# The second expert stage in two passes over halves of the tokens, with weight rings of three

### What does this kernel compute?

```python
# layer 3: attention, q from the normed x, k = v = ctx_512, 32 query heads of size 8 over 8 key heads
x = x + tanh(g_xattn[1]) * attention(layernorm(x), ctx_512, ctx_512)
# layer 4
xf = layernorm(x)                                     # 1024 tokens x 256
s = sigmoid(xf @ Wr.T + br)                           # 32 experts
sg = s.reshape(T, 8, 4)
group_w = top_k(sg, 2)[0].sum(-1)                     # best 4 of 8 groups by the sum of two
idx = top_k(masked_to_the_best_groups, 6)[1]
w = 2.5 * s[idx] / s[idx].sum(-1)
gate = zeros(T, 32); gate[rows, idx] += w
for e in range(32):                                   # dense: every token through every expert
    acc += gate[:, e] * (square(relu(xf @ W1[e].T)) @ W2[e].T)      # 256 -> 128 -> 256
shared = square(relu(xf @ Ws1.T)) @ Ws2.T             # 256 -> 256 -> 256
x = x + tanh(g_ffn[1]) * (shared + acc)
```

### What was edited?

Layer 4 is taken in two passes: all 34 chunks over the first 512 tokens, then all 34 over the second 512. Unit u works on half u // 34 and chunk u % 34, so every chunk's weights are loaded, and split into high and low, twice. w_raw, w_hi and w_lo have three slots instead of two; cwB has two slots of 512 tokens (256 KB a load). The high part of the activations (act_hi) is made on ScalarE and no longer on VectorE; relu and square of the shared chunks move from ScalarE to VectorE. The routing of the first 512 tokens lies wholly inside attention, from step 45 of 64 on, with its weights written out at the end; that of the second 512 lies among units 2 to 23. The weight row of chunk 2 is loaded like the others, where it was spread by a matmul before. The output of the first pass is added and stored at the start of the second. The hardware loops over chunks are unrolled.

```diff
+NUNIT = 2 * NC1
+WRING = 3
...
-        w_hi = sb("w_hi", [P, 2, W1], F32R)
-        w_lo = sb("w_lo", [P, 2, W1], F32R)
-        cwB = sb("cwB", [P, 2, T])
+        w_hi = sb("w_hi", [P, WRING, W1], F32R)
+        w_lo = sb("w_lo", [P, WRING, W1], F32R)
+        cwB = sb("cwB", [P, 2, HALF])
...
-        w_raw = sb("w_raw", [P, 2, W1])
+        w_raw = sb("w_raw", [P, WRING, W1])
...
-        XBANK = [[0, 1, 4, 2], [0, 1, 6, 7]]
+        XBANK = [[0, 1, 4, 2], [7, 7, 6, 7]]
         LGBANK = (7, 7, 7, 3)
-        LTBANK = (0, 1)
-        CWB = (3, 2)
-        CWU = (3, 2)
+        LTBANK = (7, 3)
+        CWB = (3, 3)
...
-        D_STATS, D_APPLY, D_FLIP, D_LOGITS, D_STATS2, D_APPLY2, D_ROUTE = 4, 6, 8, 9, 9, 11, 10
+        F_STATS, F_APPLY, F_FLIP = {45: 0, 46: 1}, {47: 0, 48: 1}, {51: 0, 52: 1}
+        F_LOGITS, F_BACK, F_EXP, F_CW, F_CWS = 55, 57, 58, 62, 63
+        F_ROUTE = {57: (0,), 58: (1, 2, 3, 4), 59: (5, 6), 60: (7,), 61: (8, 9)}
+        G_STATS, G_APPLY = 49, 50
+        G_FLIP, G_LOGITS, G_BACK, G_EXP, G_CW, G_CWS = 2, 4, 6, 7, 22, 23
+        G_ROUTE = {6: 0, 8: 1, 9: 2, 10: 3, 11: 4, 12: 5, 13: 6, 14: 7, 15: 8, 16: 9}
...
-            def load(c, slot):
-
-                sp.dma_start(w_raw[:, slot, :], w1_d[c]).then_inc(w_in[1][slot], 16)
-
-            def load_cw(c, slot):
-
-                row = cw1_d[bass.ds(c - SHARED, 1), :]
-                sp.dma_start(cwB[:, slot, :], row.broadcast_to([P, T])).then_inc(cw_in[slot], 16)
-
-            def other_loads(first):
-
-                with sp.Fori(first, NC1 // 2) as i:
-                    for slot in range(2):
-                        sp.wait_ge(wlo_done, 2 * i + (slot - 1))
-                        load(2 * i + slot, slot)
-
-                        sp.wait_ge(gated_done, 4 * i + (2 * slot - 2) - DONE0)
-                        load_cw(2 * i + slot, slot)
-
-            for slot in range(2):
-                load(slot, slot)
+            def load(u):
+
+                if u >= WRING:
+                    sp.wait_ge(wlo_done, u - WRING + 1)
+                sp.dma_start(w_raw[:, u % WRING, :], w1_d[u % NC1]).then_inc(w_in[1][u % WRING], 16)
+
+            def load_cw(u):
+
+                h, c = u // NC1, u % NC1
+                if u >= 2:
+                    sp.wait_ge(gated_done, u - 1)
+                row = cw1_d[c - SHARED:c - SHARED + 1, h * HALF:(h + 1) * HALF]
+                sp.dma_start(cwB[:, u % 2, :], row.broadcast_to([P, HALF])).then_inc(cw_in[u % 2], 16)
...
-            for c in (2, 3):
-
-                sp.wait_ge(wlo_done, c - 1)
-                load(c, c % 2)
-            sp.wait_ge(cw_written, 32)
-            load_cw(3, 1)
-            other_loads(2)
             ot = out_d.rearrange("b (s p) d -> p (b s) d", p=P)
-            for q in range(4):
+            for u in range(NUNIT):
+                if u + WRING < NUNIT:
+                    load(u + WRING)
+                if u == SHARED:
+                    sp.wait_ge(cw_written, 16)
+                if u == NC1 + SHARED:
+                    sp.wait_ge(cw_written, 32)
+                if u % NC1 >= SHARED:
+                    load_cw(u)
+                if u in (NC1 + 4, NC1 + 5):
+                    q = u - NC1 - 4
+                    sp.wait_ge(x_done[2], q + 1)
+                    sp.dma_start(ot[:, 2 * q:2 * q + 2], x[:, 2 * q:2 * q + 2]).then_inc(out_done, 16)
+            for q in range(2, 4):
...
-            def w_low(c, slot):
-
-                pool.wait_ge(whi_done, c + 1)
-                pool.tensor_tensor(w_lo[:, slot, :], w_raw[:, slot, :], w_hi[:, slot, :].bitcast(F32),
+            def w_low(u):
+
+                pool.wait_ge(whi_done, u + 1)
+                pool.tensor_tensor(w_lo[:, u % WRING, :], w_raw[:, u % WRING, :], w_hi[:, u % WRING, :].bitcast(F32),
                                    ALU.subtract).then_inc(wlo_done, 1)
...
+            w_low(0)
             add_o(4 * NB - 1)
-            w_low(0, 0)
             ln_rstd(13, (6, 7))
-            shared_low(0)
-            w_low(1, 1)
-            shared_low(1)
-            shared_low(2)
-            w_low(2, 0)
-            shared_low(3)
-            w_low(3, 1)
-            with pool.Fori(2, NC1 // 2) as i:
-                for slot in range(2):
-                    w_low(2 * i + slot, slot)
+            for u in range(1, NUNIT):
+                w_low(u)
...
-            def w_high(c, slot):
-
-                sc.wait_ge(w_in[1][slot], 8 * (c - slot) + 16)
-                sc.activation(w_hi[:, slot, :], w_raw[:, slot, :], ACT.Copy).then_inc(whi_done, 1)
+            def w_high(u):
+
+                sc.wait_ge(w_in[1][u % WRING], 16 * (u // WRING + 1))
+                if u >= WRING:
+                    sc.wait_ge(down_done, u - WRING + 1)
+                sc.activation(w_hi[:, u % WRING, :], w_raw[:, u % WRING, :], ACT.Copy).then_inc(whi_done, 1)
...
+            def act_high(u):
+
+                sc.wait_ge(act_done, u + 1)
+                if u >= 2:
+                    sc.wait_ge(down_done, u - 1)
+                sc.activation(act_hi[:, u % 2], nonlin[:, u % 2], ACT.Copy).then_inc(acthi_done, 1)
...
+                if step in (59, 60, 61):
+                    w_high(step - 59)
             save_oq(4 * NB - 1)
 
 
-            w_high(0, 0)
-            shared(0)
-            x_high(1)
-            save_logits(1)
-            next_high(0, 0, first=True)
-            route_exp(2)
-            shared(1)
             save_cw(0)
-            shared(2)
-            save_spread(0)
-            next_high(1, 1)
-            shared(3)
-            save_cw(1)
-            save_spread(1)
-            experts_late()
+            for u in range(NUNIT):
+                act_high(u)
+                if u == G_FLIP:
+                    x_high(2)
+                    x_high(3)
+                if u == G_LOGITS:
+                    save_logits(1)
+                if u == G_EXP:
+                    route_exp(2)
+                if u == G_CWS:
+                    save_cw(1)
+                if 1 <= u and u + WRING - 1 < NUNIT:
+                    w_high(u + WRING - 1)
...
+                def inner(u):
+
+                    h, slot = u // NC1, u % WRING
+                    pe.wait_ge(whi_done, u + 1)
+                    if u >= 2:
+                        pe.wait_ge(act_done, u - 1)
                     m = 0
...
+                        if m == 4:
+                            pe.wait_ge(wlo_done, u + 1)
...
+                def down(u):
+
+                    h, c, slot = u // NC1, u % NC1, u % WRING
+                    pe.wait_ge(acthi_done, u + 1)
+                    if u == NC1:
+                        pe.wait_ge(lgT_saved, 2)
+                        pe.wait_ge(xlo_ready, 2 * KC)
...
+                inner(0)
+                for u in range(1, NUNIT):
+                    if u == NC1:
+                        pe.wait_ge(xlo_ready, 2 * KC)
+                    inner(u)
+                    down(u - 1)
+                    if u == G_FLIP:
+                        pe.wait_ge(ot_read, 4 * NB)
+                        x_flip(2)
+                        x_flip(3)
+                    if u == G_LOGITS:
+                        logits(1)
+                    if u == G_BACK:
+                        logits_flip(1)
+                    if u == G_CW:
+                        flip_cw(1)
+                down(NUNIT - 1)
...
+            def unit_act(u):
+
+                h, c = u // NC1, u % NC1
+                gated, w = product[:, 0], cwB[:, u % 2, :]
+                ve.wait_ge(gate_ready, u + 1)
+                if u:
+                    ve.wait_ge(act_done, u)
+                if c < SHARED:
+                    ve.tensor_scalar(gated, bank[u % 2], 0.0, None, ALU.max).then_inc(gated_done, 1)
+                else:
+                    ve.wait_ge(cw_in[u % 2], 16 * (h * (NC1 - SHARED) // 2 + c // 2))
+                    ve.scalar_tensor_tensor(gated, bank[u % 2], 0.0, w, ALU.max, ALU.mult).then_inc(gated_done, 1)
+                ve.wait_ge(gated_done, u + 1)
+                if u >= 2:
+                    ve.wait_ge(actlo_done, u - 1)
+                ve.scalar_tensor_tensor(nonlin[:, u % 2], bank[u % 2], 0.0, gated, ALU.max, ALU.mult).then_inc(act_done, 1)
+
+            def unit_low(u):
+
+                ve.wait_ge(acthi_done, u + 1)
+                if u >= 2:
+                    ve.wait_ge(down_done, u - 1)
+                ve.tensor_tensor(act_lo[:, u % 2], nonlin[:, u % 2], act_hi[:, u % 2].bitcast(F32),
+                                 ALU.subtract).then_inc(actlo_done, 1)
+
             def experts():
-                def block_act(c, slot, h, weights="loaded"):
-
-                    blk = 2 * c + h
-                    gated, act = product[:, 0], product[:, 1]
-                    w = cwB[:, slot, h * HALF:(h + 1) * HALF]
-                    if weights == "loaded":
-                        ve.wait_ge(cw_in[slot], 8 * (c + (slot - 2)))
-                    else:
```

(266 more changed lines are left out.)

68 lines of the change are left out of this document (7 added, 61 removed).

### What does the profiler show before the change?

The page is one execution under the profiler, slowest core; times in us unless marked ns, Lnnn a source line. Parts: engine busy times, 40 slices in busy tenths (PEclk is TensorE's granted clock), DMA queues, the critical chain, the costliest instruction groups (busy, mean ns, idle before and its releaser), DMA issues.

```text
span 658.4 us, 11490 instructions
## 1 busy us (share of the span) xinstructions
PE 572.4 (87%) x3741; PEld 441.6 (67%) x3741; DVE 405.2 (62%) x948; ACT 223.1 (34%) x443; POOL 256.6 (39%) x292
## 2 busy tenths in 40 slices
PE   8867869999999999905877777777899999999996
PEld 3456858888888888704333333335699899889986
DVE  4685452222222222349686868655688888888887
ACT  2373323333333333312777777535201111111010
POOL 1122956666666666342536300113222222222221
PEclk8755769999999999966899999758899999999999
DMA  9955122222222333143020000000344434444431
GB/s 321 431 214 191 65 64 88 89 86 87 87 87 89 89 88 89 58 142 99 2 67 2 3 3 2 2 17 20 101 139 131 134 130 136 143 143 142 138 131 67
DMA packets 25893, 67.80 MB, mean 103 GB/s; under 512 B 4763, under 2 KB 12475, under 8 KB 25084
## 3 DMA queue, kind: packets, MB, share of 16 engines
q1 hardware_dynamic: 17996, 49.75, 22.1%
q0 software_dynamic: 6048, 16.52, 8.8%
q10 hardware_dynamic: 1808, 0.98, 0.6%
HBM read 56.63 MB, written 10.49 MB: 102 GB/s over the span
## 4 chain that ended last, share of the span: by engine, by line
PE 76%; DVE 10%; ACT 5%; issue 4%; DMA 3%; POOL 2%; SPq 0%; DVEq 0%; ACTq 0%; POOLq 0%
PE psum L1024 15%; PE psum L1052 14%; PE psum L790 10%; PE psum L972 8%; PE psum L965 8%; PE psum L991 4%; PE psum L993 4%; PE psum L1225 4%; PE psum L1193 4%; ACT ex L751 2%; DVE row_max L1660 2%; PE psum L936 1%; POOL cell L418 1%; DVE x L1542 1%; PE psum L838 1%
## 5 line engine op out<-in xcount | busy, mean ns | idle before, releaser
L381 POOL TENSOR_TENSOR w_lo<-w_raw,w_hi 128x512 fp32r<-128x512 f32 x34 | 53.1, 1562 | 136.8 <-ACT w_hi L578 136.8
L1660 DVE TENSOR_REDUCE row_max<-psum 128x4 f32<-128x1024 f32 x64 | 77.7, 1223 | 21.1 <-PE psum L1156 20.9
L410 POOL DMA_INDIRECT ys_scratch<-yb,to_row x63 | 62.2, 987 | 55.2 <-ACT yb L691 53.0
L751 ACT ACTIVATE ex<-psum 128x1024 f32<-128x1024 f32 x64 | 65.6, 1025 | 31.0 <-PE psum L1193 29.4
L1531 DVE COPY actT<-psum 128x256 f32<-128x256 f32 x63 | 26.8, 425 | 79.8 <-PE psum L790 79.8
L578 ACT ACTIVATE w_hi<-w_raw 128x512 fp32r<-128x512 f32 x34 | 21.5, 633 | 154.4 <-PE psum L1052 154.4
L404 POOL DMA_INDIRECT xg<-xs_scratch,from_row x63 | 61.6, 978 | 21.4 <-issue 18.3
L972 PE MATMUL psum<-w_c,xTb 128*128 x252 | 65.4, 382 | 0.0
L965 PE MATMUL psum<-w_e,xTb 128*128 x252 | 57.8, 352 | 0.7 <-ACT xTb L676 0.6
L1612 DVE SCALAR_TENSOR_TENSOR product<-psum,cwB 128x512 f32<-128x512 f32 x64 | 44.3, 692 | 17.3 <-PE psum L1024 12.9
L684 ACT ACTIVATE gated<-psum 128x224 f32<-128x224 f32 x63 | 22.5, 358 | 91.7 <-PE psum L972 91.7
(11 more groups left out here) (214 smaller groups left out, 1149.2 us busy)
## 6 DMA issues: line engine op xcount, KB each, us to landing
cwB<-cw_scratch SPq DMA_DIRECT2D x31, 512.0 KB, 3.9
w_e<-in_we SPq DMA_DIRECT2D x4, 2560.0 KB, 20.8
w_raw<-in_w SPq DMA_DIRECT2D x34, 256.0 KB, 3.8
w_c<-in_wc SPq DMA_DIRECT2D x2, 3072.0 KB, 24.0
yk<-ys_scratch SPq DMA_DIRECT2D x8, 512.0 KB, 4.3
xs_scratch<-xn SPq DMA_DIRECT2D x1, 1024.0 KB, 13.4
out_x<-x SPq DMA_DIRECT2D x4, 256.0 KB, 2.4
xg<-xs_scratch,from_row POOLq DMA_INDIRECT x63, 3.5
```

The lines of the kernel that those rows point to most:

```text
L381: pool.tensor_tensor(w_lo[:, slot, :], w_raw[:, slot, :], w_hi[:, slot, :].bitcast(F32), ALU.subtract).then_inc(wlo_done, 1)
L410: pool.indirect_dma_start(ys_d, bass.IndirectOffsetOnAxis(to_row[:, b:b + 1], 0), yb[:, b % YRING], None).then_inc(y_out[b % YRING], 16)
L751: sc.activation(ex[:, step % 3], psum[:, 4:6, :].rearrange("p g (j s) -> p (g j) s", j=2), ACT.Exp, scale=SCORE_SCALE).then_inc(exp_done, 1)
L1660: ve.tensor_reduce(row_max[:, 2 * b + st, 2 * jp:2 * jp + 2, 2 * gp:2 * gp + 2].rearrange("p j g -> p g j"), psum[:, 2 * (pr % 2):2 * (pr ...
```

### How long did it take before?

| what | value |
|---|---|
| median of 3 runs | 657.78 us (655.51 to 667.69) |
| the profiled execution: its time, its span | 660.21 us, 658.4 us |
| busy over the span: PE, DVE, ACT, POOL | 87%, 62%, 34%, 39% |
| last matmuls of attention begin | 437.17 us |
| first matmul of layer 4 begins | 440.80 us |
| last matmul of layer 4 ends | 653.82 us |
| PE, DVE, ACT, POOL busy in 500 to 550 us | 50.00, 43.55, 5.11, 14.34 us |
| PE busy and granted clock in 420 to 440 us | 15.80 us, 0.67 |
| PE busy and granted clock in 440 to 460 us | 15.50 us, 0.82 |

### What did the forecast say?

The prediction took a two-unit wait loop without matmuls, 3.9 us a unit, as the bound: 447 us to the third unit, 254 for 65 more, about 6 for the end, 707, less some 2: 705 us, range 688 to 724.

### What happened to the run time?

New time over old: 1.0858, so slower.

| kernel | median | against before |
|---|---|---|
| before | 657.78 us (655.3 to 667.69) | |
| after | 728.41 us (714.31 to 730.92) | ratio 1.0858, 95% interval 1.0782 to 1.0935 |

The change makes the kernel slower by 8.6%. The five timed executions of the kernel after lie in two groups, two at 714.3 us and three at 728.4 to 730.9; the ratio compares the quicker ones with those of before (1.0858 x 657.78 = 714 us), and the profiled execution (730.19 us, span 728.3) is one of the longer ones, so sums read from its trace come out up to 16 us larger.

What follows compares the result with a forecast made beforehand.

Steps and rivals of the forecast that it cites:

- a loop of two units at 3.9 us a unit: Layer 4: waits without a matmul, 7.8 us per two units, 3.9 a unit instead of 2.86; slower by over 2%, chance 0.83.
- The forecast sum of the turn: Layer 4, one turn over two units: operations 4.2 us, token-weight load 3.4, hand-overs 0.2, together 7.8 us.
- Its estimated term: Token-weight load in the turn: 3.4 us for 256 KB issued behind 256 KB of weights.
- The five operations: In the turn: two on VectorE 0.69 each, act_hi 0.63, w_hi 0.63, w_lo 1.56 us, together 4.2 us.
- The hand-overs: Passing work between engines in the turn, put at 0.2 us.
- The third unit at 447 us: Start of layer 4: the third unit's weights are used at about 447 us; 65 further units follow.
- The end: After the last units: last activations, matmuls, adds and store, about 6 us.
- the 2 us that the shared units of the second pass should give back: Layer 4, second pass: two shared units wait for no token weights, some 2 us off the 707 us sum.
- Without the loop the change saves 10 to 15 us: Whole kernel: one VectorE operation less, filled start and tail shorter by two adds alone would save 10 to 15 us.
- this case: Token weights land before VectorE asks: 68 units from 439 us end near 638, kernel 647 us; faster by over 2%, chance 0.11.
- The rival of more bytes: Layer 4, rival raised with the experiments: doubled weight loads crowd transfers whatever the order, above 700 us; no chance given.

### Why was the prediction right in its main step, and where its numbers were off?

**The main cause of the slowdown** is a loop through the program orders of four engines (VectorE, ScalarE, GpSimd, SyncE) and a transfer, with no matmul in it. SyncE issues the small load of unit u's token weights behind the load of unit u+3's weights; that one waits until GpSimd has made w_lo of unit u; this waits for ScalarE's w_hi of unit u, which in ScalarE's order stands behind act_hi of unit u-2; and that needs VectorE's two operations of unit u-2, the first of which waits for its own token weights. In the trace after, a turn of two units takes 7.95 us by the median, and on the mean of 65 units it is 4.03 us a unit, where TensorE needs 2.86. Queueing the token weights ahead of the weights, and nothing else, brought layer 4 from 278.9 to 207.8 us and the kernel to 649.6 us, 0.9836 of the kernel before (interval 0.9759 to 0.9913), where it had been 1.0858. That is the whole slowdown and more.

**Slower, by a loop of two units at 3.9 us a unit: right in the mechanism.** The forecast sum of the turn was 7.8 us; a turn in the trace is 7.82, the median of all is 7.95. Its estimated term, 3.4 us from the issue of 256 KB of token weights behind 256 KB of weights, is 3.4 us as the median of the 64 loads. That the sum fits to 0.02 us is luck in part, as two misses cancel in that turn. The five operations were forecast at 4.2 us and take 3.85: w_lo takes 1.30 us and not the 1.56 of the kernel before, and act_hi adds only 0.53 us before w_hi starts. In their place stands SyncE's issue of the weight load, 0.33 us, which the sum left out. The hand-overs, put at 0.2 us with no measured row behind them, are 0.3. The mean is above the forecast, 4.03 us a unit, since some landings are late: the turn after the one of 7.82 us has one of 4.73 us. Over 65 units this term was 8 us short (261.7 us instead of 254).

**The third unit at 447 us: wrong, the largest miss.** It used its token weights at 458.70 us. I had taken the first units of layer 4 to run without a break once attention was over. They don't: from the first matmul of layer 4 to that product are 13.4 us, and 13.1 us in the kernel with the token weights first, where I had allowed 8. The chain there in the kernel after (start us, us, what):

```profile
449.39 0.67 DVE bn L1243 x2
...
450.61 1.08 POOL rstd L377
451.69 1.25 POOL w_lo L382
452.94 0.04 issue
452.98 1.22 PE psum L997 x2
454.20 2.56 PE psum L1014 x12
456.76 1.92 PE psum L997 x6
```

It runs through VectorE's layer norm of the last 256 tokens behind unit 0, GpSimd's 1.08 us for the reciprocals of their standard deviations (rstd), and only behind it w_lo of unit 1, which TensorE waits for in its third pair of matmuls. The matmuls were slow as well: the 12 of a second product took 2.56 us where they take 1.43 later, at a mean granted clock of 0.64 from 440 to 460 us. From 452 to 456 us it was 0.50, the level of 1.2 GHz, after TensorE had been busy for only 0.86 of the 4 us before. Wait and clock together are the 5.4 us of the miss; no run parts them. The other 6.3 us are that layer 4 began at 445.3 us and not at 439. That belongs to the single execution: with the same program up to that point, it began at 432.1, 434.3, 437.0 and 439.3 us in the profiled executions of the four kernels of the experiments.

**The end: 6 us forecast, 7.9 us measured** (720.36 to 728.3), and the 2 us that the shared units of the second pass should give back are there: the three units from 587.37 to 597.86 us took 10.5 us and not 3 x 4.03 = 12.1. They are part of the measured 261.7 us, so they are not taken off a second time: from 707 us, the forecast before those 2 us came off, the steps give 707 + 12 + 8 + 2 = 729 us of span, against 728.3. The median of 728.41 us is 4 us above the range of 688 to 724; by the ratio to before the kernel takes 714 us, which lies within it, 9 us above the 705 forecast. The steps are read in an execution of 730.19 us, and no trace shows which of them are smaller in one of 714.

**Without the loop the change saves 10 to 15 us: right in size by a run, its reasons only in part.** With the token weights queued first the kernel is 649.6 us beside 661.63 us of before on the same chip, about 11 us by the ratio, 6 to 16 by its interval; the forecast for this case was 647 us. Layer 4 is 5.2 us shorter than before (207.8 instead of 213.0) with the same 2.82 to 2.86 us a unit. The reasons that the forecast gave were one VectorE operation less, a filled start of layer 4 and a shorter tail. In the first 20 us of layer 4 TensorE is busy for 15.7 us, before it was 16.3; over the first 40 us it is 35.7 instead of 33.9. The tail behind the last matmul is 4.2 us instead of 4.6. The rest of the 14.3 us between the two profiled spans, 8.7 us, lies ahead of layer 4, where the start of one and the same program spreads over 13 us, so it is not shown to be a gain. No run took one part alone.

**The rival of more bytes** falls twice. The reordered kernel moves the same bytes at 174 instead of 127 GB/s and is not slowed by them. And 16.8 MB of further loads added 54 us to layer 4 when they stood ahead of the token weights on the loop, but 11 us when they stood behind them in the reordered kernel. Bytes are not free, though: off the loop, at 88% of the transfer engines' time, landings grew from 3.3 to 4.1 us.

**What an open loop hides:** with w_hi made ahead of act_hi, the two-unit loop opened at another of its links, and layer 4 fell to 246.7 us, but a loop of one unit (3.45 us: w_hi, act_hi, act_lo, end of the second product) took its place. So the loop could be opened at either link, and only one of the two was free of a new one. act_lo took 1.38 us there and not 0.69, while GpSimd made w_lo. By estimate the new turn would be 2.76 us without that, below TensorE's 2.86 us a unit; no run tried it.

### What carries over to other kernels?

Before moving waits about, write down for each engine and each queue its order, and follow the waits backwards from one unit to the earlier one it rests on: the time of a turn over the number of units that it spans is a floor on the stage. Here the ring depth sets that number: with three slots w_hi of unit u stands behind act_hi of unit u-2, and by the waits of the program a fourth slot would put it behind that of unit u-3 and stretch the turn over three units. No run tried that. A load that is needed soon must not be queued behind one that waits for a buffer far down the same chain, even if that one is needed much later. When every engine is part idle and the chain of waits repeats with a transfer in it, compare the length of a turn with the bound engine's time, before looking at bytes.

### What did the runs show of the hardware?

VectorE and GpSimd got in each other's way by who started first. act_lo (VectorE, both inputs in SBUF) takes 0.69 us alone. Where it started 0.48 us into GpSimd's w_lo of 1.29 us, it took 1.37 us, and w_lo kept its 1.29; over 500 to 640 us of that kernel, with w_hi made ahead of act_hi, 35 of 40 act_lo took more than 1.2 us. In the kernel before the order was the other way: act_lo started 0.25 us ahead of w_lo (563.03 and 563.28 us), kept its 0.69 us, and w_lo took 1.60 us.

The Trainium skill, in "SBUF — State Buffer", section "Who interferes with whom", states that a VectorE instruction with two SBUF inputs contends with a GpSimd instruction that reads SBUF, and that "Issue order, not op shape, decides who blocks". The trace agrees on who is held up. The page also calls the port pair that the two share "an exclusive lock". If the loser waits for the other's whole instruction, act_lo would by estimate have ended 0.81 + 0.69 = 1.50 us after its start, and the trace has 1.37 us; w_lo in the kernel before would have taken 1.29 + 0.44 = 1.73 us, and the trace has 1.60. Both are held up for most of the overlap, 0.13 us less than all of it.
